# Hadamard kernel: the last transform reads 128 neighbouring lines as its stationary operand

**Profiler page.** The page is one execution under the profiler, slowest core; times in us unless marked ns, Lnnn a source line. Parts: engine busy times, 40 slices in busy tenths (PEclk is TensorE's granted clock), DMA queues, the critical chain, the costliest instruction groups (busy, mean ns, idle before and its releaser), DMA issues.

```text
span 914.8 us, 19510 instructions; the slowest of 8 cores (901.6 to 914.8 us)
## 1 busy us (share of the span) xinstructions
PE 781.9 (85%) x8340; PEld 650.1 (71%) x8340; DVE 507.9 (56%) x694; ACT 574.4 (63%) x691; POOL 298.1 (33%) x196
## 2 busy tenths in 40 slices
PE   2877975418969998999999999877997999999996
PEld 0335454314329988999999996227996999999995
DVE  0211311003874756777777775773773777777775
ACT  0211213203759937888888884567965888888882
POOL 0000000000000004767677772000002776767674
PEclk9999997667998999999999999997998999999999
DMA  8999989773956750465555657955670354545555
GB/s 254 322 327 320 287 239 325 233 219 89 328 165 277 328 178 3 162 184 186 182 176 174 183 171 221 331 200 229 265 287 2 117 177 153 177 152 172 160 163 160
DMA packets 60724, 189.41 MB, mean 207 GB/s; under 512 B 10848, under 2 KB 13536, under 8 KB 55520
## 3 DMA queue, kind: packets, MB, share of 16 engines
q1 hardware_dynamic: 56448, 170.32, 57.0%
q10 hardware_dynamic: 4192, 17.86, 6.4%
HBM read 119.47 MB, written 68.68 MB: 206 GB/s over the span
## 4 chain that ended last, share of the span: by engine, by line
PE 71%; DMA 18%; ACT 4%; DVE 4%; issue 3%; SPq 1%; ACTq 0%; DVEq 0%
PE psum L689 14%; PE psum L714 13%; PE psum L705 12%; PE psum L674 10%; DMA image<-x_modes 7%; PE psum L696 7%; PE psum L218 4%; DMA xin<-x_conv 4%; PE psum L625 3%; DMA mixed_modes<-rows 3%; DMA soft<-x_conv 2%; PE psum L635 2%; PE psum L249 2%; ACT image L726 2%; PE psum L610 2%
## 5 line engine op out<-in xcount | busy, mean ns | idle before, releaser
L816 POOL TENSOR_TENSOR soft<-soft,sign 128x1024 f32<-128x1024 f32 x64 | 137.3, 2146 | 601.8 <-ACT soft L794 601.8
L517 POOL TENSOR_TENSOR freq<-soft 128x512 f32<-128x512 f32 x128 | 160.5, 1274 | 5.0
L714 PE MATMUL psum<-wht_full,along_h 128*128 128x128 f32 x1024 | 131.6, 282 | 6.6 <-DVE along_h L924 6.6
L689 PEld LDWEIGHTS psum<-wht_full,gathered 128*128 128x128 f32 x992 | 128.4, 199 | 5.1 <-issue 0.2
L714 PEld LDWEIGHTS psum<-wht_full,along_h 128*128 128x128 f32 x1024 | 125.6, 196 | 8.4 <-issue 8.4
L689 PE MATMUL psum<-wht_full,gathered 128*128 128x128 f32 x992 | 128.3, 283 | 0.0
L674 PE MATMUL psum<-mix,image 128*128 128x128 f32 x1024 | 120.5, 282 | 6.4 <-ACT image L726 5.1
L705 PE MATMUL psum<-wht_full,freq 128*128 128x128 f32 x1024 | 125.0, 275 | 0.0
L674 PEld LDWEIGHTS psum<-mix,image 128*128 128x128 f32 x1024 | 119.7, 199 | 7.1 <-issue 5.2
L705 PEld LDWEIGHTS psum<-wht_full,freq 128*128 128x128 f32 x1024 | 119.4, 192 | 0.3
L891 DVE TENSOR_TENSOR soft<-psum,thr 128x1024 f32<-128x1024 f32 x64 | 78.3, 1224 | 70.3 <-ACT psum L786 70.3
(11 more groups left out here) (67 smaller groups left out, 817.7 us busy)
## 6 DMA issues: line engine op xcount, KB each, us to landing
image<-x_modes SPq DMA_DIRECT2D x16, 2048.0 KB, 22.8
resid<-normed SPq DMA_DIRECT2D x126, 256.0 KB, 3.9
y<-resid SPq DMA_DIRECT2D x63, 512.0 KB, 2.8
normed<-image SPq DMA_DIRECT2D x12, 2048.0 KB, 7.0
xin<-x_conv SPq DMA_DIRECT2D x40, 512.0 KB, 8.8
image<-mode_w ACTq DMA_DIRECT2D x8, 2048.0 KB, 32.1
gathered<-x_conv SPq DMA_DIRECT2D x8, 512.0 KB, 9.2
sign<-x_conv SPq DMA_DIRECT2D x8, 512.0 KB, 8.9
```

The costliest lines, as they stand in the source:

```text
L517: engine.tensor_tensor(freq[:, i % 2, s], part[:, :, 0], part[:, :, 1], op).then_inc(freq_made, 1)
L689: mm = pe.matmul(psum[:, bank + o, at:at + P], rows_of, k["wht_full"][:, :], start=True, stop=True)
L714: mm = pe.matmul(psum[:, bank + o, W * r + P * s:W * r + P * s + P], along_h[:, s, o, r::2], k["wht_full"][:, :], start=True, stop=True)
L816: pool.tensor_tensor(part, part, sign[:, i % 2, :], ALU.mult).then_inc(soft_made, 1)
```

**Starting point.**

- time, median of 3 (range): 910.59 us (909.34 to 910.72)
- profiled execution, slowest core: 914.8 us
- spans of the 8 cores: 901.6 to 914.8 us
- PE busy (share of the span): 781.9 us (85%)
- ACT busy: 574.4 us (63%)
- DVE busy: 507.9 us (56%)
- POOL busy: 298.1 us (33%)
- HBM traffic over the span: 206 GB/s
- resid<-normed DMA: x126, 256.0 KB, 3.9 us from issue to landing
- y<-resid DMA: x63, 512.0 KB, 2.8 us

**Task.**

```python
def _L1_conv_ref(x, w_r, w_i, w_j, w_k, T):
    f = fwht(fwht(x, axis=-1), axis=-2)
    Wq = quaternion_weight(w_r, w_i, w_j, w_k)
    f = jnp.einsum('oc,bchw->bohw', Wq, f)
    f = jnp.sign(f) * jnp.maximum(jnp.abs(f) - T, 0.0)
    y = ifwht(ifwht(f, axis=-1), axis=-2)
    return y + x
```

**Modification.** Three layouts change together. The stationary operand of `inv_w` becomes 128 neighbouring lines, lines 128r to 128r+127, so that partition p of the result holds the lines p and p+128. The residual must lie in the same way, so each of its two DMAs now fills all 128 partitions with one line of 1 KB for each channel, where it filled 64 partitions with runs of two lines, 2 KB. The y store likewise writes 1 KB runs instead of 2 KB runs. The number of DMAs and of matmuls, their bytes and their shapes stay.

```diff
-    normed_r = normed_dram.rearrange("b f (s o) (p r) w -> b s f p o (r w)", p=HALF, o=2)
-    y_r = y_out.rearrange("b (s o) (p r) w -> b s p o (r w)", p=P, o=2)
+    normed_r = normed_dram.rearrange("b f (s o) p w -> b s f p o w", o=2)
+    y_r = y_out.rearrange("b (s o) (r p) w -> b s p (o r) w", p=P, o=2)
...
                         for f in range(2):
-                            sp.dma_start(layer_input(b, s)[HALF * f:HALF * f + HALF].rearrange("p (o q) -> p o q", o=2),
+                            sp.dma_start(layer_input(b, s).rearrange("p (o f w) -> p f o w", o=2, f=2)[:, f],
                                          normed_r[b, s, f]).then_inc(r_in[s % 2], 16)
...
-                        result = layer_input(b, s - 1).rearrange("p (o q) -> p o q", o=2)
+                        result = layer_input(b, s - 1).rearrange("p (n w) -> p n w", w=W)
                         begin = 0
                         if is_last(b, s - 1):
-                            begin = 1
+                            begin = 2
...
                                     mm = pe.matmul(psum[:, bank + o, W * r + P * s:W * r + P * s + P],
-                                                   along_h[:, s, o, r::2], k["wht_full"][:, :],
+                                                   along_h[:, s, o, P * r:P * r + P], k["wht_full"][:, :],
                                                    start=True, stop=True)
```

**Outcome.** New time over old: 0.9941, so faster.

| | before | after |
|---|---|---|
| time, median of the runs of the comparison | 911.0 us | 905.99 us |
| ratio to before (95% interval) | | 0.9941 (0.9925 to 0.9958) |
| profiled execution, slowest core | 914.8 us | 902.6 us |
| PE busy | 781.9 us | 779.5 us |
| DMA packets | 60724 | 93493 |

The kernel became 0.6% faster: 911.0 x (1 - 0.9941) = 5.4 us, with an interval of 3.8 to 6.8 us. The ratio leaves out the few executions in which one die ran at a lower clock, so it is not quite the ratio of the two medians. The profiled spans are single executions and lie further apart (12.2 us), because more than the change is in them: the first group of the first loop (L689) starts at 338.00 us in the trace before and at 332.79 us in the trace after, 5.2 us apart ahead of anything that the change touches.

What follows compares the result with a forecast made beforehand. The prediction took TensorE to bound the loop: 910.6 us, less 5.6 us for the shorter L714 group, plus 0.5 us for the last store, gives 905.5 us, range 902.5 to 910.5.

Steps and rivals of the forecast that it cites:

- TensorE sets the pace of the loop: In the 32 steps of each image TensorE is busy throughout; a turn is 6.47 us of matmul groups without gaps.
- The size of the saving, read from a sister group: L714, made contiguous, should drop from 1.88 to the 1.79 us of contiguous L705, saving 0.09 us a turn.
- The saving comes in about 62 turns: TensorE bounds about 62 of 64 loop turns, each saving 0.09 us, 5.6 us in all.
- That the stride is what makes 1.88 out of 1.79: In L689 and L714 the operand's stride of two elements costs 0.09 us: 117.5 ns a record against 112.
- The DMA share rises to about 0.8, if half of a packet's time is fixed: Residual and y in 1 KB runs, twice the packets: DMA engines' busy share rises from 0.59 and still fits.
- the rival: 1 KB packets as slow as 2 KB: share nearly 1.2, turn some 0.6 us longer, about 948 us; slower given 0.10.
- The last store gets 0.5 us longer: After the end of the loops, the last store was to take perhaps 0.5 us more, added to the forecast time.

**Why the prediction was right.**

The main cause: in the loop of the second layer TensorE has no gap, and the group of 16 matmul records of the last transform (L714) takes 1.79 us with neighbouring elements as its stationary operand, where it took 1.88 us with every second one. The two images make about 62 such turns of the loop, and 62 x 0.09 us = 5.6 us; 5.4 us were measured (ratio 0.9941, 0.9925 to 0.9958). A turn took 6.46 us before and 6.37 us after. With the matmul edit alone it was 6.37 us and the ratio 0.9922 (0.9889 to 0.9956); with the DMA layouts alone it was 6.47 us, as before, and the ratio 0.9974 (0.9942 to 1.0007).

- **TensorE sets the pace of the loop.** Right. It was busy 100.00 of 100 us from 400 to 500 us before and after, with ScalarE at 87.98 us after. The shorter group went into the turn in full: 6.46 us became 6.37 us.
- **The size of the saving, read from a sister group.** Right. The 0.09 us were the difference to another group of 16 equal matmuls. The one that already read neighbouring elements (L705) took 1.79 us, the two with a stride of two (L689 and L714) 1.88 us, and L714 moved to exactly 1.79 us. The loads of its stationary operand show it as well: 196 ns each before, 192 ns after.
- **The saving comes in about 62 turns.** Right. From the first addition of a full residual to the last, the loop of the first image took 3.3 us less and that of the second 2.5 us less, 5.8 us together.
- **That the stride is what makes 1.88 out of 1.79.** Right, and now shown: with a stride of four the same group took 3.73 us and with a stride of eight 3.81 us, and the kernel 1026.26 and 1030.87 us.
- **The DMA share rises to about 0.8, if half of a packet's time is fixed.** Wrong, and so was its arithmetic: twice the packets, each at three quarters of the time, would be 0.59 x 1.5 = 0.89. From 400 to 500 us the share was 0.59 before and 0.60 after. Of the kernel before, from 740 to 840 us (queue, kind: packets, MB, share of 16 engines):

```profile
q1 hardware_dynamic: 8681, 16.27, 52.4%
resid<-normed SPq DMA_DIRECT2D x31, 256.0 KB, 3.8
y<-resid SPq DMA_DIRECT2D x16, 512.0 KB, 2.9
```

  and of the kernel after:

```profile
q1 hardware_dynamic: 16871, 16.51, 51.1%
resid<-normed SPq DMA_DIRECT2D x32, 256.0 KB, 2.9
y<-resid SPq DMA_DIRECT2D x16, 512.0 KB, 3.4
```

  With runs of 2 KB a packet took 0.524 x 1600 us / 8681 = 97 ns on average (16 engines for 100 us), and with runs of 1 KB 0.511 x 1600 / 16871 = 48 ns (with the DMA layouts alone 51 ns): with half of it fixed it would have been 73 ns. The time that a residual load needs fell (3.8 to 2.9 us), that of a y store rose (2.9 to 3.4 us), and together they stayed below 7 us while a residual buffer, one of two, has two turns (12.7 us) for both. The addition of the residual (L917) waited only for the matmuls, never for a residual. So the rival, that a 1 KB packet takes as long as one of 2 KB and store and load pace the loop at about 948 us, was far off. Its size was not worked out either: a share of 0.59 x 2 = 1.18 would by itself lengthen a turn by 0.18 x 6.47 = 1.2 us and not by 0.6.
- **The last store gets 0.5 us longer.** Wrong, but small, and no row stood behind it. The stores of the last step took 2.1 us from issue to landing before and after (y<-xin, 256 KB each). The net saving forecast was 5.6 - 0.5 = 5.1 us and 5.4 were measured; the interval of 3.8 to 6.8 us is too wide to tell the two sums apart, so the time does not show this miss.
- **What no term of the sum held.** The granted clock of TensorE in the last two steps varies from core to core in one execution. On the slowest core after the change it was 1.00 while TensorE was busy for only 0.56 of 2 us (887 to 889 us), then fell to 0.50 (1.2 GHz) with TensorE busy without a gap, rose, and fell again, and the last L714 took 3.29 us where it took 2.04 us on five of the eight cores. Before the change four of the eight cores, the slowest not among them, had such a long group (3.43 to 3.65 us in one of their last two). So it comes with either kernel; how much of the 5.4 us it added or hid was not measured.

**What to carry to other kernels.**

Where TensorE has no gap and the moving side has only 128 columns, compare the groups of equal shape: a difference per record between them is a price list for layouts, here 0.09 us in 16 records for a stride of two fp32 elements. Then ask which engine pays for the new layout. Here no engine paid, because only DMAs had to be laid out anew and they had room; when the stationary operand of the forward transform (L689) was made contiguous too, ScalarE had to pay for the same 5 ns a record with a copy of 2.06 us instead of 1.12, and the kernel became 1.7% slower than with the change alone.

**What the runs showed of the hardware.**

For a stationary operand of 128 fp32 elements a partition the cost of a stride was a step, not a slope: 112 ns a record with neighbouring elements, 117.5 ns at a stride of two, 233 ns at four (3.73 us / 16) and 238 ns at eight. At 256 elements (L689 of an image's first step, 3.77 us for 16 at a granted clock of 1.00) it is 236 ns, no more than at eight. In the first image the same group took 3.85 us while the granted clock was 0.50 for most of it, after TensorE had waited since 336 us, so at this stride the time hardly depended on the clock:

```profile
338.00 3.85 PE psum L689 x16
687.00 3.77 PE psum L689 x16
339.00:340.00 1.00, 1.00 (x6) 1.00 (x6) 0.50 0.06 16
688.00:689.00 1.00, 1.00 (x6) 1.00 (x6) 1.00 0.00 0
```

These are the two groups in the chain of waits of the kernel before and two stretches of the same trace (stretch, PE and PEld of L689 alone, PEclk, DMA share, GB/s): six records in 1 us at either clock.

The Trainium skill, "SBUF — State Buffer", section "Door 1: The DMA port swizzle", says that SBUF has 16-byte lines and that at least two accesses must fall in a line for full rate. The step between a stride of two fp32 (two in a line) and four (one in a line) agrees with it; two in a line was not wholly free here (117.5 against 112 ns), and there the measurement decides. The section also puts at 4 fp32 how far one can stride for free; a stride of four took 233 ns here, and the measurement decides again. That lines of 16 bytes are the mechanism is a reading: the runs show only the times. ScalarE's copy fits too: 1.12 us with two adjacent elements at a time, 2.06 us with one. No run tried a copy at another stride, so for ScalarE this is a reading, not shown.

Over the whole span the residual loads landed sooner in the kernels in which they filled 128 partitions in runs of 1 KB (3.0 to 3.1 us) than in the two in which they filled 64 in runs of 2 KB (3.9 us). The Trainium skill, "SBUF — State Buffer", section "Door 1: The DMA port swizzle", says that partitions 0 to 63 reach only 8 of the 16 ports of SBUF for DMAs, and partitions 64 to 127 the other 8. The loads agree in direction, but the number of partitions and the length of the runs changed together, so which of the two did it stays open; no part of it could be seen in the loop's turn (6.47 us with the DMA layouts alone).
